# A three-layer graph network on one core: softmax and aggregation by groups of up to 8 tiles within the gather loop, and another spread of the node tiles

**Trace summary.** One profiled execution on the slowest core, in us unless ns is written; L12 is line 12 of the kernel. 1 busy time (PEld: TensorE's weight loads), 2 busy tenths in 40 slices (PEclk: granted clock), 3 DMA queues, 4 the chain that ended last, 5 costly groups with the idle time before them and its releaser, 6 DMA issues. The chain is left out here.

```text
span 2726.5 us, 54025 instructions
## 1 busy us (share of the span) xinstructions
PE 2181.5 (80%) x13921; PEld 1712.4 (63%) x13921; DVE 1840.7 (68%) x9427; ACT 1358.5 (50%) x2956; POOL 1507.3 (55%) x1577
## 2 busy tenths in 40 slices
PE   1699999999888888878777698977779886447763
PEld 1577777776677677756656465766556575436663
DVE  3466767678788888868666675766666674148774
ACT  0477777778576676666434233544423443003332
POOL 1777777711777777704777000677500277726776
PEclk6899999999999999999999799989889998559886
DMA  6467776654555555564555375555557554435552
GB/s 70 97 169 180 176 182 174 178 165 143 132 144 143 147 148 142 136 90 124 162 158 167 112 216 172 162 156 162 154 144 216 144 164 135 121 104 177 166 169 72
DMA packets 630087, 407.12 MB, mean 149 GB/s; under 512 B 154499, under 2 KB 560654, under 8 KB 629886
## 3 DMA queue, kind: packets, MB, share of 16 engines
q1 hardware_dynamic: 572221, 328.25, 43.9%
q0 software_dynamic: 50176, 75.81, 11.7%
q10 hardware_dynamic: 7488, 0.71, 0.4%
HBM read 211.44 MB, written 194.63 MB: 149 GB/s over the span
## 5 line engine op out<-in xcount | busy, mean ns | idle before, releaser
L965 POOL DMA_INDIRECT er<-u,gi x588 | 557.4, 948 | 690.1 <-DMA gi<-srcslot_d 502.6
L407 ACT ACTIVATE ob<-zb,fbias,ri 128x128 f32<-128x128 f32 x784 | 321.4, 482 | 295.1 <-DMA out_rows<-ob 295.1
L1549 DVE CUSTOM_DVE_ANT_0 junk<-bank,er 128x129 f32<-128x129 f32 x588 | 136.1, 288 | 256.4 <-DMA er<-u,gi 256.4
L947 POOL DMA_INDIRECT er<-in_x,gi x196 | 185.6, 947 | 168.1 <-DMA gm<-in_xsrc_idx 104.3
L638 DVE TENSOR_SCALAR sel<-bseg,ordcol,alpha_c 128x128 f32<-128x128 uint8 x588 | 203.3, 349 | 85.0 <-PE bank L1187 79.7
L980 POOL DMA_INDIRECT out_rows<-e,gi x196 | 191.1, 975 | 116.2 <-issue 111.0
L927 POOL DMA_INDIRECT er<-in_x,gi x196 | 189.6, 968 | 114.6 <-issue 60.2
L460 DVE TENSOR_TENSOR zb<-bank,x 128x512 f32<-128x512 f32 x196 | 133.8, 683 | 151.5 <-issue 82.4
L323 PEld LDWEIGHTS bank<-ws_s,h2T 128*128 128x128 f32 x1568 | 224.1, 206 | 10.4
L930 POOL DMA_INDIRECT map_d<-slotv,gm x196 | 194.2, 991 | 59.7 <-issue 54.8
L1178 PE MATMUL bank<-sel,er 128*128 128x128 f32 x1176 | 167.5, 289 | 71.8 <-DVE g1T L649 66.4
(11 more groups left out here) (215 smaller groups left out, 5087.5 us busy)
## 6 DMA issues: line engine op xcount, KB each, us to landing
xr<-in_x SPq DMA_DIRECT2D x196, 256.0 KB
u<-e SPq DMA_DIRECT2D x196, 256.0 KB
out_rows<-ob SPq DMA_DIRECT2D x196, 256.0 KB
hs_d<-er SPq DMA_DIRECT2D x147, 256.0 KB
er<-hs_d SPq DMA_DIRECT2D x147, 256.0 KB, 3.8
u<-r SPq DMA_DIRECT2D x98, 256.0 KB
bseg<-seg_d SPq DMA_DIRECT2D x147, 128.0 KB, 3.9
msg_d<-mrow SPq DMA_DIRECT2D x49, 256.0 KB
```

Of the source, the lines that this page charges most:

```text
L407: op = nc.scalar.activation(ob[:, k, j, :], zb[:, u % 4, j, :], ACT.Identity, scale=ri[:, u % 4, 0, j:j + 1], bias=fbias[:, u % 4, j:j + 1])
L965: gp.indirect_dma_start(er[:, k, j, 0:D], None, U[l], bass.IndirectOffsetOnAxis(gi[:, k, j:j + 1], 0)).then_inc(ag_in[k], 16)
```

**Old kernel.**

| | before |
|---|---|
| time, median of 3 runs | 2734.82 us |
| the profiled execution: its time | 2728.49 us |
| its span | 2726.5 us |
| PE busy | 2181.5 us (80%) |
| PEld busy | 1712.4 us (63%) |
| DVE busy | 1840.7 us (68%) |
| ACT busy | 1358.5 us (50%) |
| POOL busy | 1507.3 us (55%) |
| DMA | 407.12 MB, mean 149 GB/s |

**Task.**

```python
# first network
tmp  = relu(concat([x[src], edge_attr_3]) @ W1.T + b1)
h_N  = segment_sum(tmp, dst)
x    = layernorm(x + relu(concat([x, h_N]) @ W2.T))
# second network, three layers, relu between them
h = x
for l in range(3):
    q, k, v, skip = (h @ W[l] + b[l] for W, b in ((Wq, bq), (Wk, bk), (Wv, bv), (Ws, bs)))
    logits = sum(q[dst] * k[src], -1) / sqrt(128)
    m = segment_max(logits, dst);  e = exp(logits - m[dst])
    z = segment_sum(e, dst);       alpha = e / maximum(z[dst], 1e-16)
    h = segment_sum(alpha[:, None] * v[src], dst) + skip
    if l < 2: h = relu(h)
out = layernorm(x + h)
```

**Modification.** In layers 0 and 1 the steps `a_step`, softmax and `b_step` become one loop, `layer_step`. The tiles form seven groups of 8, 8, 8, 8, 8, 5 and 4. When the logits of a group are there, its softmax runs over four iterations (offsets 3 to 6 from the group's last tile): maxima and sums within a chunk on up to 32 lanes, between chunks in one row, with the maximum and the sum of the segment that is open at the group's end carried to the next group; the aggregate carried over is scaled by `carry_w`. The aggregation of tile i - 14 (`LAG`) runs in the iteration of tile i. Node tiles stand at every fourth iteration in layers 0 and 1 and at every iteration in layer 2, whose aggregation stays a stage of its own behind the loop (`out_step`); its softmax goes by groups as well. The masks for the groups are computed at the start and stored in `lanes_d` and `link_d`, from which each group reads its own.

The buffers change with it: the aggregation in layers 0 and 1 has one PSUM bank where it had two, for each of its steps, the logits have one pair of banks where they had two pairs, the ring of `bseg` has 4 slots where it had 8, and the rows read back have a ring of their own with 3 slots. Of the node tiles 18 start in each of layers 0 and 1, where it was 30, and 36 in layer 2, where it was 12; the later steps of a tile follow in up to nine further iterations that hold node work.

```diff
-A_EVERY = 2
 SRC_NODES = FIRST
 DST_NODES = SRC_NODES + iterations_end(SRC_LAST) - FIRST
-A_NODES = [DST_NODES + iterations_end(DST_LAST) - FIRST + l * (iterations_end(A_LAST) - FIRST) // A_EVERY for l in range(LAYERS)]
 FIX = 3
+GROUPS = (8, 8, 8, 8, 8, 5, 4)
+NG = len(GROUPS)
+GROUP_FIRST = [sum(GROUPS[:g]) for g in range(NG + 1)]
+GC = J * max(GROUPS)
+MASKS = 7
+LAG = max(GROUPS) + 6
+LAYER_END = [NT + LAG + 3] * (LAYERS - 1) + [NT + 6]
+NODE_EVERY = [4] * (LAYERS - 1) + [1]
...
+def layer_nodes(l):
+
+    return [i for i in range(FIRST, LAYER_END[l]) if i % NODE_EVERY[l] == 0]
+
+
+LAYER_NODES = [DST_NODES + iterations_end(DST_LAST) - FIRST + sum(len(layer_nodes(k)) for k in range(l)) for l in range(LAYERS)]
+
+
+def group_of(i, phase):
+
+    g = [g for g in range(NG) if i == GROUP_FIRST[g + 1] - 1 + phase]
+    return g[0] if g else None
...
+        def layer_steps(l, step):
+
+            n = LAYER_NODES[l]
+            for i in range(FIRST, LAYER_END[l]):
+                on = [0 <= i - s < NT for s in range(-8, 80)]
+                if i % NODE_EVERY[l]:
+                    step(i, lambda s: on[s + 8], (0, 0, lambda s: False))
+                else:
+                    seen = [0 <= n - s < DENSE_TILES for s in range(-8, 20)]
+                    step(i, lambda s: on[s + 8], (n, n % UNROLL, lambda s: seen[s + 8]))
+                    n += 1
...
-        def carry(dve, t, k, segs, j, ps, chain, at):
+        def carry(dve, t, k, segs, j, ps, chain, at, weight=None, linked=None):
 
             after(dve, chain, at + j)
             before = g1T[:, k, j * P - 1:j * P] if j else g1T[:, 1 - k, T - 1:T]
             if isinstance(t, int) and t == 0 and j == 0:
                 before = zcol[:, :]
+            if weight is not None:
+                nc.vector.tensor_tensor(carry_col[:, :], before, weight, ALU.mult).then_inc(s_vl, 1)
+                linked[0] += 1
+                dve.wait_ge(s_vl, linked[0])
+                before = carry_col[:, :]
             nc.vector.scalar_tensor_tensor(g1T[:, k, j * P:(j + 1) * P], segs[:, j, 1, :],
...
@@ SyncE @@
+                    if fused and on(LAG - 2):
+                        t = i - LAG + 2
+                        sp.wait_ge(ah_out[t % 4], slot_count(in_slot(4, t % 4, l), t, t % 4, 4))
+                        if t >= 3:
+                            sp.wait_ge(b_e[0], count(b0, t - 3))
+                        sp.dma_start(hr[:, t % 3], edge_rows(hs_d, t)).then_inc(hr_in[t % 3], 16)
+                        if t >= 4:
+                            sp.wait_ge(b_v[1], count(4 * b0, t - 4, 4))
+                        sp.dma_start(bseg[:, t % 4], seg_rows(t)).then_inc(seg_in[t % 4], 16)
+                    if fused and on(LAG + 2):
+                        t = i - LAG - 2
+                        sp.wait_ge(b_rows, count(b0, t))
+                        sp.dma_start(edge_rows(U[l + 1], t), e1[:, t % 2]).then_inc(e1_out[t % 2], 16)
...
@@ TensorE @@
+                def layer_step(i, on, node, l=l, b0=b0):
+                    fused = l < LAYERS - 1
+                    g = group_of(i, 3)
+                    if g is not None:
+                        c, n = chunks_of(g)
+                        pe.wait_ge(a_v, count(b0, GROUP_FIRST[g + 1] - 1))
+                        if l or g:
+                            pe.wait_ge(soft_dve, soft_count(l, g, 0, 6))
+                        nc.tensor.transpose(bank[7][0:n, 0:P], logit_c[:, c:c + n], ident[:, :]).then_inc(soft_pe, 1)
+                    g = group_of(i, 4)
+                    if g is not None:
+                        c, n = chunks_of(g)
+                        pe.wait_ge(soft_dve, soft_count(l, g, 2, 6))
+                        for k, (lane, e) in enumerate(((lane_m, 0), (lane_m, P - 1), (lane_z, 0), (lane_z, P - 1))):
+                            mm = nc.tensor.matmul(bank[7][0:1, P + k * GC:P + k * GC + n], lane[:, e:e + 1], ident[:, 0:n],
+                                                  start=True, stop=True)
+                        mm.then_inc(soft_pe, 1)
+                    g = group_of(i, 5)
+                    if g is not None:
+                        c, n = chunks_of(g)
+                        pe.wait_ge(soft_dve, soft_count(l, g, 4, 6))
+                        for k in range(2):
+                            nc.tensor.matmul(bank[7][0:n, 3 * P + k:3 * P + k + 1], row_fac[0:1, k, 0:n], one[0:1, 0:1],
+                                             start=True, stop=True)
+                        nc.tensor.matmul(bank[7][:, 3 * P + 2:3 * P + 3], one[0:1, :], row_w[0:1, 0:1],
+                                         start=True, stop=True).then_inc(soft_pe, 1)
                     if on(2):
                         t, k = i - 2, i % 2
                         pe.wait_ge(fix_in[k], slot_count(in_slot(2, k, l, 32), t, k, 2, 32))
-                        if t >= 2:
-                            pe.wait_ge(a_v, count(b0, t - 2))
-                        ps = [bank[4 + 2 * (t % 2) + n][:, 0:2 * (D + 1)].rearrange("p (j f) -> p j f", j=2) for n in range(2)]
+                        if t:
...
+                            pe.wait_ge(a_v, count(b0, t - 1))
+                        ps = [bank[3 + n][:, 0:2 * (D + 1)].rearrange("p (j f) -> p j f", j=2) for n in range(2)]
...
+                    if fused and on(LAG + 1):
+                        t = i - LAG - 1
+                        if t:
+                            pe.wait_ge(b_rows, count(b0, t - 1))
+                        nc.tensor.matmul(bank[6][:, :], ws_s[:, l, :], hT[:, t * T:(t + 1) * T], start=True, stop=False)
+                        pe.wait_ge(b_v[1], count(b0 * 4, t, 4))
+                        nc.tensor.matmul(bank[6][:, :], wv_s[:, l, :], g1T[:, t % 2, :], start=False, stop=True).then_inc(b_e[1], 1)
+                    if fused and on(LAG):
+                        t = i - LAG
+                        pe.wait_ge(hr_in[t % 3], slot_count(in_slot(3, t % 3, l), t, t % 3, 3))
                         pe.wait_ge(b_v[0], count(b0, t))
+                        if t:
+                            pe.wait_ge(b_v[1], count(b0 * 4, t - 1, 4))
                         for j in range(J):
+                            mm = nc.tensor.matmul(bank[5][:, j * P:(j + 1) * P], hr[:, t % 3, j, :], sel[:, t % 2, j, :],
                                                   start=True, stop=True)
                         mm.then_inc(b_e[0], 1)
+                    node_pe(pe, *node)
+                    if fused and on(LAG + 1):
+                        t = i - LAG - 1
                         pe.wait_ge(relu_ready, count(b0, t))
                         for j in range(J):
+                            mm = nc.tensor.transpose(bank[6][:, j * P:(j + 1) * P], hT[:, t * T + j * P:t * T + (j + 1) * P],
                                                      ident[:, :])
                         mm.then_inc(b_e[2], 1)
+                    g = group_of(i, 5)
+                    if g is not None:
+                        pe.wait_ge(soft_dve, soft_count(l, g, 5, 6))
+                        nc.tensor.transpose(bank[7][:, 0:P], lane_a[:, :], ident[:, :]).then_inc(soft_pe, 1)
+                layer_steps(l, layer_step)
...
@@ ScalarE @@
+                def layer_step(i, on, node, l=l, b0=b0):
+                    fused = l < LAYERS - 1
+                    if fused and on(LAG + 2):
+                        t, k = i - LAG - 2, (i - LAG) % 2
                         act.wait_ge(b_e[2], count(b0, t))
                         if t >= 2:
                             act.wait_ge(e1_out[k], slot_count(in_slot(2, k, l + 1), t - 2, k, 2))
-                        nc.scalar.activation(e1[:, k], chunk_rows(bank[4 + k][:, :]), ACT.Copy).then_inc(b_rows, 1)
-                if l < LAYERS - 1:
-                    pipeline(act, b_step, B_LAST, flat=True)
-                    wait_all(act, b_end(l))
+                        nc.scalar.activation(e1[:, k], chunk_rows(bank[6][:, :]), ACT.Copy).then_inc(b_rows, 1)
+                    node_x(act, *node)
+                    node_act(act, *node)
+                    g = group_of(i, 3)
+                    if g is not None:
+                        c, n = chunks_of(g)
+                        act.wait_ge(soft_dve, soft_count(l, g, 1, 6))
+                        nc.scalar.activation(lane_e[0:n, :], lane_e[0:n, :], ACT.Exp).then_inc(soft_act, 1)
+                    g = group_of(i, 4)
+                    if g is not None:
+                        c, n = chunks_of(g)
+                        act.wait_ge(soft_dve, soft_count(l, g, 3, 6))
+                        nc.scalar.activation(row_x[:, 0:2 * n + 1], row_x[:, 0:2 * n + 1], ACT.Exp).then_inc(soft_act, 1)
+                    if fused and on(LAG + 1):
+                        t = i - LAG - 1
+                        act.wait_ge(b_e[1], count(b0, t))
+                        nc.scalar.activation(hT[:, t * T:(t + 1) * T], bank[6][:, :], ACT.Relu,
```

(170 more changed lines are left out.)

329 lines of the change are left out of this document (112 added, 217 removed).

**Predicted.** The prediction took PE, in place of POOL, to bound the fused loop at 5.7 us an iteration plus 0.9 us for softmax. From 2735 us, 115 saved in layers 0 and 1 and 72 lost in layer 2 gave about 2690 us, range 2610 to 2775.

**Effect.** The kernel now needs 3.2% more time.

The changed kernel takes 2822.2 us (median of 8 runs, 2815.45 to 2827.3) where the kernel before takes 2735.11 us (median of 8 runs, 2730.84 to 2737.94): a ratio of 1.0317, 95% interval 1.0303 to 1.0331. It is slower by 3.2%.

A forecast was written before the change was run, and what follows sets the result against it.

The forecast's parts named there:

- An iteration needs 5.7 us of PE, so the limit moves from POOL to PE: Fused layers 0 and 1: gather 1.4, aggregation 3.1 and a quarter of a 5 us node tile make PE the limit.
- a layer was put at 400 us: Layers 0 and 1, each: 14 x 5 + 35 x 6.6 + 17 x 4.5 + 23 us; 115 us saved in two layers.
- The start of a layer: Layers 0 and 1: 23 us named as the start, beside 14 iterations at 5 us in the layer's sum.
- the tail: Layers 0 and 1: the sum's 17 iterations at 4.5 us, without the 0.9 us softmax term.
- I guess 0.9 us an iteration: Gather loops: cost of a group's thirty-odd small linked VectorE operations and trips between PE, VectorE and ScalarE.
- A node tile costs about 5 us of PE: Node tiles: one alone takes about 5 us of PE, since 4 start in 20 us.
- Layer 2 pays: Layer 2: node tiles in about 41 gather iterations at 7.3 us; 300 + 40 + 15 = 355 us against 283, 72 lost.
- The final stage keeps its 287 us: Final stage, after layer 2's alpha: its time was claimed to stay unchanged at 287 us.
- The strongest way to end slower: All these iterations: engines stop for each other each group step, 2 us instead of 0.9, giving 2810 us; slower overall 0.22.

The follow-up runs named there:

- e1: Not a run: a buffer in the kernels, copied on ScalarE once per iteration; its copies are used to time iterations.

**Why the prediction was wrong.**

The main cause of the measured outcome is the softmax by groups. With it left out the changed kernel took 2597 us in place of 2822, and the three layers were 78, 77 and 66 us shorter: 222 us for 21 groups. The three single softmaxes of the kernel before took about 24 us each, 73 in all. So cutting the softmax into groups cost about 149 us more than what it replaced, and fusing gave less than that.

The rest of the account follows from the stage times, as an estimate, since it takes off the 24 us and rests on one run without the groups' softmax. Without any softmax, layers 0 and 1 go from 869 to 762 us: 108 us gained, by fusing and by moving 24 node tiles out. Layer 2, which takes these tiles in (36 start there, where 12 did), goes from 259 to 297 us: 38 lost. With the 149 us, and 16 us lost ahead of and behind the layers, that makes up the 96 us between the two profiled spans. By place, 80 of them lie in layer 2, and the two fused layers, which were to pay for it, paid nothing: 917.1 us, after 917.7. The move of node tiles alone already loses: made in the kernel before (20, 20 and 32 start), it took layer 2 from 283 to 351 us, gave 23 us back in layers 0 and 1, and made the kernel 1.75% slower.

Point by point:

- "An iteration needs 5.7 us of PE, so the limit moves from POOL to PE" held without the softmax: PE was 91% busy at the full granted clock, in a period of four iterations of about 24.6 us, 6.2 us each, of which 5.6 us busy. The two layers without softmax came to 761.5 us, against 737 forecast (a layer was put at 400 us, 31.5 of them for the groups); 24 us of the miss lie here. The start of a layer took less than its forecast, the overlapped iterations 6.2 us each in place of 5.7, and those of the tail 5.9 in place of 4.5.
- "I guess 0.9 us an iteration" for the groups is the step that failed: the term was too small and stood in too few iterations. It made 31.5 us a fused layer, 7 us a group in the 35 iterations in which gather and aggregation overlap, and nothing in the start and the tail. Measured: 78 and 77 us a layer, 11 us for each of seven groups. By the copies of `e1` in both kernels, 56 and 53 us of them lie in 32 overlapped iterations, 19 and 21 in the tail, where the last groups' steps stand, and 3 in the start. What a group costs in the fused layers is 6.0 us of more idle time of PE, 3.3 us of slower matmuls and 1.8 us of the softmax's own matmuls, while its 29 VectorE operations are busy 8.3 us. The single softmax that was removed took 24 us a layer. Trading it for seven chains costs 54 us a layer; 93 us of the miss lie here.
- "A node tile costs about 5 us of PE" held: 4.8 us a slot in the fused layers, by leaving 18 slots out of each.
- "Layer 2 pays", 355 us forecast and 72 us lost: 362.9 us measured, 80 lost. Its parts nearly fit as well: without the groups the forecast is 41 x 6.4 + 40 = 302 us, and 297 were measured to the last logits; the groups were put at 37 + 15 = 52 us and cost 66. The old loop would have been slower than this: with the node tiles moved into it (32 start there), it took 325 us to its last logits. In the old order the logits of a tile stand one iteration later and behind `zb`, and POOL waited 67 us for them in 300 us of layer 2; in the new one, without the groups' softmax, 5.5 us in 280, and 21 us for the stores to `hs_d`, where it was 2. This was read from the traces and not tried alone.
- "The final stage keeps its 287 us" was off by 9 us, and 8 us more are lost before layer 0. Before, the loads for the final stage were issued during the softmax; now they follow it, and VectorE stands idle 5 us for `bseg`, in a row of the changed kernel's timeline:
```profile
2531.51 1.11 DVE L684 TENSOR_SCALAR sel<-bseg,ordcol,alpha_c 128x128 f32<-128x128 uint8 x4 [4.98 <-DMA bseg<-seg_d]
```
  At the start the first gather of the source stage moved from 54.9 to 60.2 us, behind the computing and storing of the masks; neither was isolated.
- The strongest way to end slower, engines that stop for each other at every group step, is what happened, and it was given too little weight: the groups were costed by a guess and not by counting operations in the diff against the rows of small operations. That the 2810 us named for it are within 12 us of the median is in part luck. Its 2 us an iteration would put about 877 us in the two fused layers (917 measured) and 400 in layer 2 (363 measured), and these misses cancel.

Undoing a part would not have saved the change: with four groups instead of seven the kernel took 2767.66 us, still 1.3% slower than before. Its fused layers took 889.5 us, 28 less than before the change, but layer 2, which kept its node tiles, 336.8 us, 54 more. Whether fewer groups together with another spread of the node tiles would beat the kernel before was not tried.

**What to carry to other kernels.**

A softmax, or any chain of small dependent operations, that is cut into groups so as to overlap costs its whole chain once per group: count the operations, take the duration of the smallest similar row, add the hand-overs between the engines, and multiply by the groups before anything is credited to the overlap. An overlapped loop hides a chain only where the in-order queues of the busy engine have no instruction behind it that waits for it; check what each engine's next iteration begins with. Work that used to fill idle engine time, here the node tiles beside a POOL-bound gather, has to go somewhere when the idle time is used up: add up the stage that receives it as well.

**What the runs showed of the hardware.**

The number of lanes cost nothing on VectorE here: a reciprocal of 128 elements a lane took 0.94 us on 16, 32 and 52 lanes. The row on 16 lanes, and a row of the changed kernel's view by tile, which gives the subtraction in three widths, with minimum, median and maximum in ns:
```profile
L1644 DVE RECIPROCAL lane_f<-lane_f 16x128 f32<-16x128 f32 x3 | 2.8, 941 | 0.1
...
L1624 DVE TENSOR_TENSOR lane_e<-bank,lane_m x21: 278/278/279, 1304.8 to 2516.5; 32x128 f32<-32x128 f32 x15, 20x128 f32<-20x128 f32 x3, 16x128 f32<-16x128 f32 x3
```
The stops also cost TensorE's clock. Rows of the changed kernel's timeline, from one group of layer 1:
```profile
1944.68 1.92 PE L1200 MATMUL bank<-hT,ws_s 128*128 128x512 f32 x2
...
1960.11 1.28 ACT L472 ACT_TABLE_LOAD   x1
...
1967.28 1.02 PE L1200 MATMUL bank<-hT,ws_s 128*128 128x512 f32 x2
```
and windows over the first and the last of these products (length, busy us of each engine, granted clock, DMA share, GB/s):
```profile
1944.70:1946.60 1.90, 1.90 (x4) 0.87 (x4) 0.94 (x8) 0.00 (x0) 0.58 (x1) 0.50 0.33 83
...
1967.30:1968.30 1.00, 1.00 (x5) 0.52 (x4) 1.00 (x9) 0.00 (x0) 0.00 (x0) 1.00 0.00 0
```
The same product took 1.92 us at a granted clock of 0.50, the 1.2 GHz level, after PE had stood idle 2.24 and 1.46 us in the group's first steps, and 1.02 us two iterations later at 1.00, the 2.4 GHz level. Over the two fused layers the mean granted clock was 0.88 with the groups' softmax, and 0.94 with it left out. The same matmuls took 46 us more in these layers, 3.3 us of the 11 us a group.

Exponentials between square roots make ScalarE load a table: 1.28 us in the second of the rows above, ahead of the node tile's root, and so ahead of the relu that PE waits for. The Trainium skill, "ScalarE: Activation LUTs", section "What ACT_TABLE_LOAD costs", gives about 1283 ns for the load; the row agrees. The changed kernel loads a table 52 times, 51 of them for roots and the groups' exponentials, where the kernel before does it 8 times and the changed kernel without the groups' softmax 2 times. The rows of the 51 (count, busy us, mean ns, idle time before):
```profile
L472 ACT ACT_TABLE_LOAD x26 | 33.4, 1283 | 8.3 <-issue 7.9
L1373 ACT ACT_TABLE_LOAD x17 | 21.8, 1283 | 0.3
L1378 ACT ACT_TABLE_LOAD x8 | 10.3, 1283 | 0.1
```
How much of a group's cost these loads are was not isolated.
